# A five-layer gated graph network on one core: the first eight steps of four queues written out in a new order

## The chip, the cores and the metric

One NeuronCore of a Trainium2 chip runs the kernel; the metric is the time of one execution in microseconds on the device. The kernel before was timed in three runs: median 376.16 us (376.09 to 376.35).

## The reference, cut to what matters

64 graphs of 128 nodes with 128 features, 5 layers, float32. `w_ih` and `w_hh` (384 x 128 each) and their biases are shared by the layers; `weight[l]` is 128 x 128.

```
h = relu(layernorm(x))                    # over the features, eps 1e-5
A = (adj != 0)
for l in range(5):
    m   = h @ weight[l]
    agg = A^T m                           # per graph
    gi, gh = agg @ w_ih.T + b_ih, h @ w_hh.T + b_hh
    r = sigmoid(gi_r + gh_r); z = sigmoid(gi_z + gh_z)
    n = tanh(gi_n + r * gh_n)
    h = (1 - z) * n + z * h
out = x + h * mask
```

## The kernel before, in words

**Tiling.** Four graphs form a group of 512 columns; there are 16 groups. A group in a layer is an item (g, l), and `item_order` puts the 80 items in one fixed order, a group's layers at least four items apart. It begins (0,0) (1,0) (2,0) (3,0) (4,0) (0,1) (5,0) (1,1) (2,1) (6,0) (0,2), so the first five steps bring five groups in. The steps 0 to 79 are the items in that order. Each float32 operand of a product is split into a high and a low half in float16 (tiles with `_hl`, and `nat0`, `nat`), and a product is made of three matmuls (`product`, L365).

**Entering.** SP loads x and the adjacency of a group (L257, L260). VectorE takes the mean and variance (`statistics`, L611), POOL the root (`root_of_variance`, L831: a small operation, a power of 128 x 4, and two more small ones for groups in `ACT_NORMS`, L121). The group is normalised into the one bank `ps_x`, on ACT (`act_normalise`, L464) or on VectorE (`normalise`, L623). ACT makes the high half (`nat_high`, L473), VectorE the low one (`nat_low`, L632), the bank is then free for the next group, and SP turns both halves with a transposing transfer (`turn_h0`, L269). POOL adds them to float32 h0 (`h0`, L850). `edge_matrix` (L606) makes A in float16 on VectorE.

**A step k on TensorE** (L449 to L457) is `from_h(k)` (three products in this order: z, r, hn), `aggregate(k + 1)` into the one bank `ps_agg`, and `from_agg(k)` (r, in, z). The r product of `from_h(k)` waits for `sigmoid_r(k - 1)`, the hn product for `rhn(k - 1)`, the aggregate for `agg_low(k - 1)` of the bank's earlier content, for the edges, and for nat: in layer 0 `nat_low`, later the transposing transfer of the state that comes back (`turn_h`, L274). The `in` product waits for `pre_n(k - 1)`. Step 0 also waits for the low half of w_hh (`whh_lo_ready`) and the copies `v_copy` (L533), `from_agg` for `v_low`.

**The other engines in a step:** ACT `agg_high` (L480), `sigmoid_r` (L484), `sigmoid_z` (L489), `tanh` (L495), which waits for `update(k - 2)`, and `h_high` (L527); VectorE `agg_low` (L638), `rhn` (L643), `pre_n` (L651), `zdiff` (L657); POOL `difference` (L855), `update` (L863), `h_low` (L869). A step's chain is: r, rhn, pre_n, tanh, difference, zdiff, update, h_high, h_low, and SP's `turn_h`.

**What sets the order.** Every engine runs its instructions in program order and stands at the first one whose semaphore is not there yet. The order of each queue is written by hand before the loop over steps (ACT L548 to L574, VectorE L762 to L783, POOL L876 to L891, SP L321 to L334) and by the loop after it (ACT L575, VectorE L784, POOL L898), where lists such as `norm_step` and `stat_step` (L203 to L207) say at which step a group's work comes. SP's queue is a plan sorted by due times (L313 to L335). Nothing is decided while the kernel runs.

## Time and profile before

| | |
|---|---|
| median of three runs | 376.16 us |
| the profiled execution, its time | 376.26 us |
| its span in the trace | 374.4 us |
| TensorE busy | 360.3 us, 96% |
| POOL busy | 312.8 us, 84% |
| VectorE busy | 304.7 us, 81% |
| ACT busy | 284.3 us, 76% |
| mean granted TensorE clock | 0.994 |

The span is what the trace covers; the profiled execution's own time has 1.9 us more around it. Times in the rows are from the span's start. TensorE's matmuls overlap, so a row's duration is longer than the distance to the next one; its pace is read from the starts.

### The profile page before, as it was taken

Reading aid. Unit: us, or ns where it says so; the run is one execution under the profiler, and the core shown is the slowest. Engines: PE = TensorE matmul, PEld = TensorE weight load, DVE = VectorE, ACT = ScalarE, POOL = GpSimd, SP = SyncE. Lnnn points to the kernel's source line nnn. Section 1 sums busy time; section 2 is a strip of 40 time slices with the busy share of each in tenths; the row PEclk is TensorE's granted clock in tenths of the full one; section 3 lists DMA queues with packets and bytes.
Section 4 is the critical chain, followed back from the end, with each engine's and each line's share of the span. In section 5 each row is a group of like instructions: output and inputs, shape, how many; then the busy total and the mean of one; then the engine's idle time right before and its main releaser. Section 6 shows DMA issues by size and latency. Waiting matters only on the chain.

```text
span 374.4 us, 6508 instructions
## 1 busy us (share of the span) xinstructions
PE 360.3 (96%) x2144; PEld 184.8 (49%) x2144; DVE 304.7 (81%) x603; ACT 284.3 (76%) x436; POOL 312.8 (84%) x287
## 2 busy tenths in 40 slices
PE   7899999999999999999999999999999999999991
PEld 5444455455555545555555555555555555555440
DVE  4999888888778998989879897798756868677896
ACT  3996687888878778787887878788788786878653
POOL 3669999999899898899898998898798687878663
PEclk9999999999999999999999999999999999999997
DMA  7767925576665373764816837447183338644242
GB/s 217 169 142 170 146 44 86 100 168 102 129 61 102 76 129 60 142 115 112 140 31 131 124 57 125 45 64 134 26 131 71 52 63 120 106 86 75 47 72 89
DMA packets 163776, 37.98 MB, mean 101 GB/s; under 512 B 144928, under 2 KB 163616, under 8 KB 163744
## 3 DMA queue, kind: packets, MB, share of 16 engines
q1 hardware_dynamic: 162640, 36.79, 54.1%
q10 hardware_dynamic: 1104, 0.79, 0.7%
q8 instruction: 17, 0.28, 0.3%
q14 instruction: 15, 0.12, 0.1%
HBM read 12.40 MB, written 4.19 MB: 44 GB/s over the span
## 4 chain that ended last, share of the span: by engine, by line
PE 76%; DVE 10%; POOL 5%; ACT 3%; issue 3%; DMA 1%; DVEq 0%; SPq 0%; ACTq 0%; POOLq 0%
PE ps_r L369 8%; PE ps_r L368 8%; PE ps_r L367 8%; PE ps_z L369 7%; PE ps_z L367 7%; PE ps_z L368 7%; PE ps_agg L362 4%; PE ps_agg L361 4%; PE ps_hn L367 4%; PE ps_hn L369 4%; PE ps_hn L368 4%; PE ps_in L369 4%; PE ps_in L367 4%; PE ps_in L368 4%; DVE t L648 2%
## 5 line engine op out<-in xcount | busy, mean ns | idle before, releaser
L866 POOL TENSOR_TENSOR hT<-n,d 128x512 f32<-128x512 f32 x79 | 100.8, 1276 | 37.1 <-DVE d L660 37.1
L860 POOL TENSOR_TENSOR d<-hT,n 128x512 f32<-128x512 f32 x79 | 102.0, 1291 | 2.9 <-ACT n L499 2.9
L499 ACT ACTIVATE n<-t,bih,unscale 128x512 f32<-128x512 f32 x79 | 64.2, 813 | 31.4 <-DVE t L654 31.4
L640 DVE TENSOR_TENSOR agg_hl<-ps_agg,agg_hl 128x512 f16<-128x512 f32 x80 | 54.8, 685 | 39.6 <-ACT agg_hl L482 39.1
L873 POOL TENSOR_TENSOR hT_hl<-hT,hT_hl 128x512 f16<-128x512 f32 x64 | 74.2, 1159 | 3.9 <-ACT hT_hl L531 3.7
L492 ACT ACTIVATE ps_z<-ps_z,bsum,unscale 128x512 f32<-128x512 f32 x79 | 59.2, 749 | 7.5 <-PE ps_z L369 7.0
L486 ACT ACTIVATE r<-ps_r,bsum,unscale 128x512 f32<-128x512 f32 x79 | 61.5, 779 | 4.2
L648 DVE SCALAR_TENSOR_TENSOR t<-ps_hn,bhn,r 128x512 f32<-128x512 f32 x79 | 59.0, 747 | 6.3 <-ACT r L486 4.0
L482 ACT CAST agg_hl<-ps_agg 128x512 f16<-128x512 f32 x80 | 46.6, 582 | 23.0 <-PE ps_agg L362 22.8
L654 DVE TENSOR_TENSOR t<-ps_in,t 128x512 f32<-128x512 f32 x79 | 54.7, 692 | 8.6 <-DVE t L648 0.5
L660 DVE TENSOR_TENSOR d<-ps_z,d 128x512 f32<-128x512 f32 x79 | 53.9, 682 | 3.5 <-POOL d L860 3.3
L531 ACT CAST hT_hl<-hT 128x512 f16<-128x512 f32 x64 | 39.0, 610 | 10.4 <-POOL hT L866 10.3
L361 PE MATMUL ps_agg<-edges,nat 128*128 128x128 f16 x320 | 44.3, 219 | 0.8 <-DVE agg_hl L640 0.7
L362 PE MATMUL ps_agg<-edges,nat 128*128 128x128 f16 x320 | 44.3, 219 | 0.0
L361 PEld LDWEIGHTS ps_agg<-edges,nat 128*128 128x128 f16 x320 | 31.3, 98 | 10.6 <-issue 1.4
L362 PEld LDWEIGHTS ps_agg<-edges,nat 128*128 128x128 f16 x320 | 31.3, 98 | 9.2
L367 PE MATMUL ps_hn<-hT_hl,whh_hl 128*128 128x512 f16 x80 | 30.4, 380 | 1.3 <-DVE t L648 1.3
L367 PE MATMUL ps_z<-hT_hl,whh_hl 128*128 128x512 f16 x80 | 30.3, 379 | 1.3 <-DMA hT_hl<-nat 1.3
L367 PE MATMUL ps_r<-hT_hl,whh_hl 128*128 128x512 f16 x80 | 30.3, 379 | 0.3 <-ACT r L486 0.3
L368 PE MATMUL ps_r<-hT_hl,whh_hl 128*128 128x512 f16 x80 | 30.3, 379 | 0.0
L369 PE MATMUL ps_r<-hT_hl,whh_hl 128*128 128x512 f16 x80 | 30.3, 379 | 0.0
L368 PE MATMUL ps_hn<-hT_hl,whh_hl 128*128 128x512 f16 x80 | 30.3, 379 | 0.0
(116 smaller groups left out, 699.0 us busy)
## 6 DMA issues: line engine op xcount, KB each, us to landing
x_in<-in_x SPq DMA_DIRECT2D x16, 256.0 KB, 3.3
adj_in<-in_adj SPq DMA_DIRECT2D x16, 256.0 KB, 3.8
x_block<-in_x SPq DMA_DIRECT2D x48, 64.0 KB, 2.4
out<-x_block SPq DMA_DIRECT2D x48, 64.0 KB, 2.0
nat<-hT_hl SPq DMA_TRANSPOSE x64, 3.3
out<-x_in SPq DMA_DIRECT2D x2, 256.0 KB, 2.4
wt<-in_weight_t ACTq DMA_DIRECT2D x1, 320.0 KB, 5.1
hT_hl<-nat SPq DMA_TRANSPOSE x16, 3.2
```

The costliest lines, as they stand in the source:

```text
L361: nc.tensor.matmul(graph(ps_agg, b), src[:, b, :], graph(edges[g], b), start=True, stop=False)
L362: last = nc.tensor.matmul(graph(ps_agg, b), src[:, GRAPHS + b, :], graph(edges[g], b), start=False, stop=True)
L367: nc.tensor.matmul(ps[:, :], w_hi, hl[:, HI, :], start=start, stop=False)
L368: nc.tensor.matmul(ps[:, :], w_lo, hl[:, HI, :], start=False, stop=False)
L369: return nc.tensor.matmul(ps[:, :], w_hi, hl[:, LO, :], start=False, stop=stop)
L486: nc.scalar.activation(r_sb[k % 2][:, :], ps_r[:, :], ACT.Sigmoid, bias=bsum[:, 0:1], scale=unscale[:, 0:1]).then_inc(r_ready, 1)
L492: nc.scalar.activation(z[:, :], z[:, :], ACT.Sigmoid, bias=bsum[:, 1:2], scale=unscale[:, 0:1]).then_inc(z_ready, 1)
L499: nc.scalar.activation(n_sb[k % 2][:, :], t_sb[k % 2][:, :], ACT.Tanh, bias=bih[:, 2:3], scale=unscale[:, 0:1]).then_inc(n_ready, 1)
L648: nc.vector.scalar_tensor_tensor(out=t_sb[k % 2][:, :], in0=ps_hn[:, :], scalar=bhn[:, 0:1], in1=r_sb[k % 2][:, :], op0=ALU.add, op1=ALU.m ...
L860: nc.gpsimd.tensor_tensor(d_sb[k % 2][:, :], hT[g][:, :], n_sb[k % 2][:, :], ALU.subtract).then_inc(diff_ready, 1)
L866: nc.gpsimd.tensor_tensor(hT[g][:, :], n_sb[k % 2][:, :], d_sb[k % 2][:, :], ALU.add).then_inc(h_ready, 1)
L873: nc.gpsimd.tensor_tensor(hT_hl[g][:, LO, :], hT[g][:, :], hT_hl[g][:, HI, :], ALU.subtract).then_inc(h_lo_ready, 1)
```

## The change

- Group 4 joins the groups that ACT normalises (`ACT_NORMS`), so POOL's root of group 4 has its two more small operations.
- The order of ACT, VectorE and POOL for steps 0 to 7 (`RAMP = 8`) is written out in full; the loops start at step 8 and are the same from there, with the cases of the first steps gone. One instruction of step 7, the high half of v of layer 2, is moved into the written part.
- ACT: `act_normalise(1)` and `nat_high(1)` stand ahead of `v_copy(4)` and `v_high(0)`; `sigmoid_r(0)` ahead of group 3; group 4 is normalised between `agg_high(2)` and `sigmoid_z(0)`; later `h_high` is no longer always ahead of `sigmoid_z` and `tanh`. The waits for `unscale` and the biases go into `sigmoid_r(0)`; `v_high` has a wait of its own for `scale`.
- VectorE: `edge_matrix(0)` ahead of `nat_low(0)`; `nat_low(1)` ahead of `statistics(3)`; `agg_low(0)` ahead of `v_low(0)`; `edge_matrix(2)` ahead of `v_low(1)`, `nat_low(2)` and `statistics(4)`; `rhn` ahead of the next `agg_low` in steps 0, 1 and 3.
- POOL: `h0(2)` ahead of `difference(0)`; `root_of_variance(5)` and `h0(3)` ahead of `update(0)`; some differences ahead of the update of the step before.
- SP: the adjacency of group 1 ahead of `turn_h0(0)`; x of group 6 ahead of `turn_h0(4)`; the rest of the plan keeps its order.

The diff, cut to the changed lines and their neighbours:

```diff
@@ -118,7 +118,7 @@

-        ACT_NORMS = (1, 2, 3)
+        ACT_NORMS = (1, 2, 3, 4)
         DVE_NORMS = [g for g in range(G) if g not in ACT_NORMS]
@@ -200,11 +200,7 @@

-        stat_step = [-1, -1, -1, -1, -1, 1] + [stat_of[g] for g in range(FIRST_GROUPS, G)]
-        norm_step = [-1, -1, -1, 0, 0, 2] + [norm_of[g] for g in range(FIRST_GROUPS, G)]
-        nat_hi_step = [-1, -1, -1, 0, 1, 3] + [norm_of[g] + 1 for g in range(FIRST_GROUPS, G)]
-        nat_lo_step = [-1, -1, -1, 0, 1, 3] + [norm_of[g] + 1 for g in range(FIRST_GROUPS, G)]
-        edge_step = [-1, -1, -1, -1, -1, 3] + [norm_of[g] + 1 for g in range(FIRST_GROUPS, G)]
+        RAMP = 8
         LATE_V = {2: 8, 3: 13, 4: 18}
@@ -220,10 +216,10 @@

-        holders = [("norm", g) for g in range(G) if norm_step[g] < 0]
+        holders = [("norm", g) for g in range(FIRST_GROUPS)]
         for step in range(ITEMS + 3):
             holders += [("out", k) for k in LEAVING if k + 2 == step and k not in (LAST, LAST - 2)]
-            holders += [("norm", g) for g in range(G) if norm_step[g] == step]
+            holders += [("norm", g) for g in range(FIRST_GROUPS, G) if norm_of[g] == step]

@@ -316,22 +312,28 @@
             plan += [(max(k + 2.4, nxt - 2.5), 1, turn_h, k) for nxt, k in comes_back]
-            plan += [(max(nat_lo_step[g], -0.5) + (0.7 if g < FIRST_GROUPS else 1.7), 0, turn_h0, g) for g in range(2, G)]
-            plan += [(max(FIRST_AT[g] - 14, 2.0 if g < 7 else 2.6), 2, load, g) for g in range(FIRST_GROUPS, G)]
+            plan += [(3.7, 0, turn_h0, 5)]
+            plan += [(norm_of[g] + 2.7, 0, turn_h0, g) for g in range(FIRST_GROUPS, G)]
+            plan += [(max(FIRST_AT[g] - 14, 2.6), 2, load, g) for g in range(FIRST_GROUPS + 1, G)]
             load_x(0)
...
             load_x(3)
+            load_adj(1)
             turn_h0(0)
-            load_adj(1)
             load_x(4)
...
             load(5)
+            turn_h0(2)
+            turn_h0(3)
+            load_x(6)
+            turn_h0(4)
+            load_adj(6)
             for _, _, do, which in sorted(plan, key=lambda p: p[:2]):
@@ -482,6 +484,9 @@
             def sigmoid_r(k):
+                if k == 0:
+                    act.wait_ge(unscale_ready, 1)
+                    act.wait_ge(bias_ready, 1)
                 act.wait_ge(r_done, k + 1)
@@ -535,6 +540,7 @@
             def v_high(layer):
+                act.wait_ge(scale_ready, 1)
                 if layer in LATE_V:
@@ -560,25 +566,67 @@
             v_copy(3)
-            v_copy(4)
+            act_normalise(1)
             act.wait_ge(scale_ready, 1)
             nc.scalar.activation(whh_hl[:, HI, :], whh[:, :], ACT.Copy, scale=scale[:, 0:1]).then_inc(whh_hi_ready, 1)
+            nat_high(1)
+            v_copy(4)
             v_high(0)
-            act_normalise(1)
-            nat_high(1)
             agg_high(0)
+            act_normalise(2)
             v_high(1)
-            act_normalise(2)
             nat_high(2)
-            act.wait_ge(unscale_ready, 1)
-            act.wait_ge(bias_ready, 1)
-            for step in range(ITEMS):
+            agg_high(1)
+            sigmoid_r(0)
+            act_normalise(3)
+            nat_high(3)
+            v_high(2)
+            tanh(0)
+            sigmoid_r(1)
+            agg_high(2)
+            act_normalise(4)
+            sigmoid_z(0)
+            nat_high(4)
+            agg_high(3)
+            sigmoid_r(2)
+            tanh(1)
+            sigmoid_z(1)
+            h_high(0)
+            tanh(2)
+            sigmoid_z(2)
+            agg_high(4)
+            sigmoid_r(3)
+            h_high(1)
+            nat_high(5)
+            tanh(3)
+            agg_high(5)
+            sigmoid_r(4)
+            sigmoid_z(3)
+            tanh(4)
+            h_high(2)
+            sigmoid_z(4)
+            agg_high(6)
+            sigmoid_r(5)
+            h_high(3)
+            sigmoid_z(5)
+            tanh(5)
+            nat_high(6)
+            agg_high(7)
+            sigmoid_r(6)
+            h_high(4)
+            sigmoid_z(6)
+            tanh(6)
+            agg_high(8)
+            sigmoid_r(7)
+            h_high(5)
+            sigmoid_z(7)
+            tanh(7)
+            for step in range(RAMP, ITEMS):
                 if step + 1 < ITEMS:
...
                     sigmoid_r(step)
-                if 0 <= step - 2 < ITEMS:
-                    h_high(step - 2)
+                h_high(step - 2)
                 if step == LAST:
@@ -586,19 +634,15 @@
                     mask_left()
-                for g in ACT_NORMS:
-                    if norm_step[g] == step:
-                        act_normalise(g)
-                        nat_high(g)
                 if step < LAST:
                     sigmoid_z(step)
-                for g in DVE_NORMS:
-                    if nat_hi_step[g] == step:
+                for g in range(FIRST_GROUPS, G):
+                    if norm_of[g] + 1 == step:
                         nat_high(g)
...
                 for layer, at in LATE_V.items():
-                    if at == step + 1:
+                    if at == step + 1 > RAMP:
                         v_high(layer)
@@ -759,29 +803,76 @@

+            def whh_low():
+                dve.wait_ge(whh_hi_ready, 1)
+                nc.vector.scalar_tensor_tensor(out=whh_hl[:, LO, :], in0=whh[:, :], scalar=scale[:, 0:1],
+                                               in1=whh_hl[:, HI, :], op0=ALU.mult, op1=ALU.subtract).then_inc(whh_lo_ready, 1)
+
             nc.vector.memset(ones[:, :], 1.0).then_inc(ones_ready, 1)
...
             weight_bound()
+            edge_matrix(0)
             nat_low(0)
-            edge_matrix(0)
             weight_scale()
             statistics(2)
-            dve.wait_ge(whh_hi_ready, 1)
-            nc.vector.scalar_tensor_tensor(out=whh_hl[:, LO, :], in0=whh[:, :], scalar=scale[:, 0:1],
-                                           in1=whh_hl[:, HI, :], op0=ALU.mult, op1=ALU.subtract).then_inc(whh_lo_ready, 1)
+            weight_unscale()
+            edge_matrix(1)
+            whh_low()
+            nat_low(1)
+            statistics(3)
+            agg_low(0)
             v_low(0)
-            weight_unscale()
-            statistics(3)
-            nat_low(1)
-            edge_matrix(1)
-            agg_low(0)
+            edge_matrix(2)
             v_low(1)
+            nat_low(2)
             statistics(4)
-            nat_low(2)
-            edge_matrix(2)
-            for step in range(ITEMS):
+            rhn(0)
+            agg_low(1)
+            pre_n(0)
+            nat_low(3)
+            statistics(5)
+            rhn(1)
+            agg_low(2)
+            edge_matrix(3)
+            edge_matrix(4)
+            pre_n(1)
+            zdiff(0)
+            nat_low(4)
+            agg_low(3)
+            rhn(2)
+            pre_n(2)
+            normalise(5)
+            zdiff(1)
+            statistics(6)
+            rhn(3)
+            agg_low(4)
+            pre_n(3)
+            edge_matrix(5)
+            zdiff(2)
+            nat_low(5)
+            agg_low(5)
+            rhn(4)
+            pre_n(4)
+            statistics(7)
+            zdiff(3)
+            agg_low(6)
+            rhn(5)
+            pre_n(5)
+            normalise(6)
+            zdiff(4)
+            agg_low(7)
+            rhn(6)
+            nat_low(6)
+            pre_n(6)
+            zdiff(5)
+            edge_matrix(6)
+            agg_low(8)
+            rhn(7)
+            pre_n(7)
+            zdiff(6)
+            for step in range(RAMP, ITEMS):
                 if step + 1 < ITEMS:
@@ -799,10 +890,10 @@
                     pre_n(step)
-                if 1 <= step < LAST - 1:
+                if step < LAST - 1:
                     zdiff(step - 1)
                 for g in range(FIRST_GROUPS, G):
-                    if nat_lo_step[g] == step:
+                    if norm_of[g] + 1 == step:
                         nat_low(g)
@@ -811,19 +902,12 @@
                     result(step - 3)
-                if step == 0:
-                    edge_matrix(3)
-                for g in range(FIRST_GROUPS):
-                    if nat_lo_step[g] == step:
-                        nat_low(g)
-                if step == 0:
-                    edge_matrix(4)
-                for g in range(G):
-                    if norm_step[g] == step and g in DVE_NORMS:
+                for g in range(FIRST_GROUPS, G):
+                    if norm_of[g] == step:
                         normalise(g)
-                    if edge_step[g] == step:
+                    if norm_of[g] + 1 == step:
                         edge_matrix(g)
-                    if stat_step[g] == step:
+                    if stat_of[g] == step:
                         statistics(g)
@@ -887,30 +971,55 @@
             h0(0)
+            h0(1)
             root_of_variance(4)
-            h0(1)
+            h0(2)
+            difference(0)
+            root_of_variance(5)
+            h0(3)
+            update(0)
+            difference(1)
+            h_low(0)
+            difference(2)
+            update(1)
+            root_of_variance(6)
+            h_low(1)
+            h0(4)
+            update(2)
+            difference(3)
+            difference(4)
+            update(3)
+            h_low(2)
+            h0(5)
+            difference(5)
+            update(4)
+            h_low(3)
+            h_low(4)
+            update(5)
+            difference(6)
+            h_low(5)
+            update(6)
+            difference(7)
+            h_low(6)
+            root_of_variance(7)
             def add_left(i):
...

-            for step in range(ITEMS):
-                if step >= 1:
-                    update(step - 1)
+            for step in range(RAMP, ITEMS):
+                update(step - 1)
                 if step < LAST:
...
                     add_left(1)
-                if step == 1:
-                    root_of_variance(5)
-                if step >= 1:
-                    h_low(step - 1)
-                for g in range(G):
-                    if g >= 2 and FIRST_AT[g] == step + (2 if g <= 5 else 1):
+                h_low(step - 1)
+                for g in range(FIRST_GROUPS, G):
+                    if FIRST_AT[g] == step + 1:
                         h0(g)
-                    if stat_step[g] == step and g >= FIRST_GROUPS:
+                    if stat_of[g] == step:
                         root_of_variance(g)
...

```

## Rows read from the trace of the kernel before

**Rows 1.** One row per stretch: busy us of each engine, granted clock, DMA share, GB/s

```profile
13.70:50.00 36.30, 33.94 (x200) 16.23 (x201) 33.51 (x86) 28.34 (x50) 31.44 (x35) 1.00 0.77 159
50.00:360.00 310.00, 309.69 (x1856) 157.39 (x1855) 252.57 (x451) 242.75 (x358) 270.57 (x232) 1.00 0.53 92
```

**Rows 2.** What TensorE's matmuls waited for, 13.7 to 50 us: total, times, longest

```profile
PE ps_z L367 <- DMA hT_hl<-nat: 1.3, 2, 1.1
PE ps_hn L367 <- DVE t L648: 1.0, 2, 0.6
PE ps_agg L361 <- DVE agg_hl L640: 0.7, 1, 0.7
PE ps_r L367 <- ACT r L486: 0.3, 1, 0.3
```

**Rows 3.** Timeline of TensorE: start, duration, engine, line, operation

```profile
13.74 0.39 PE L367 MATMUL ps_z<-hT_hl,whh_hl 128*128 128x512 f16 x1 [1.09 <-DMA hT_hl<-nat]
...
19.37 0.39 PE L367 MATMUL ps_z<-hT_hl,whh_hl 128*128 128x512 f16 x1 [0.24 <-DMA hT_hl<-nat]
...
23.71 0.38 PE L367 MATMUL ps_z<-hT_hl,whh_hl 128*128 128x512 f16 x1
...
28.04 0.38 PE L367 MATMUL ps_z<-hT_hl,whh_hl 128*128 128x512 f16 x1
...
35.11 0.22 PE L361 MATMUL ps_agg<-edges,nat 128*128 128x128 f16 x1
...
51.73 0.38 PE L367 MATMUL ps_z<-hT_hl,whh_hl 128*128 128x512 f16 x1
```

**Rows 4.** Timeline of VectorE, 10 to 50 us

```profile
12.36 0.58 DVE L772 SCALAR_TENSOR_TENSOR whh_hl<-whh,scale,whh_hl 128x384 f16<-128x384 f32 x1
...
15.41 0.42 DVE L608 TENSOR_SCALAR edges<-adj_in 128x512 f16<-128x512 f32 x1
15.74 0.68 DVE L640 TENSOR_TENSOR agg_hl<-ps_agg,agg_hl 128x512 f16<-128x512 f32 x1
...
19.58 0.74 DVE L648 SCALAR_TENSOR_TENSOR t<-ps_hn,bhn,r 128x512 f32<-128x512 f32 x1
...
36.30 1.15 DVE L608 TENSOR_SCALAR edges<-adj_in 128x512 f16<-128x512 f32 x1
```

**Rows 5.** Timeline of ACT, 11 to 50 us

```profile
11.28 0.62 ACT L565 ACTIVATE whh_hl<-whh,scale 128x384 f16<-128x384 f32 x1 [0.41 <-DVE scale L752]
...
12.26 1.60 ACT L469 ACTIVATE ps_x<-x_in,shift,rstd 128x128 f32<-128x128 f32 x4
...
39.87 0.62 ACT L531 CAST hT_hl<-hT 128x512 f16<-128x512 f32 x1 [2.49 <-POOL hT L866]
```

**Rows 6.** From issue to landing: adjacency 1 (issued at 11.88), then x 4 (at 12.49)

```profile
DMA to landing us min/median/max: 3.1/3.1/3.1
...
DMA to landing us min/median/max: 4.4/4.4/4.4
```

**Rows 7.** Timeline of POOL, 12 to 50 us

```profile
12.53 0.47 POOL L834 TENSOR_SCALAR var_eps<-moment 128x4 f32<-128x4 f32 x1 [2.29 <-DVE moment L620]
...
15.28 1.01 POOL L839 TENSOR_TENSOR rstd<-var_eps,minus_half 128x4 f32<-128x4 f32 x1
...
16.69 1.15 POOL L852 TENSOR_TENSOR hT<-hT_hl 128x512 f32<-128x512 f16 x1
...
22.57 1.27 POOL L860 TENSOR_TENSOR d<-hT,n 128x512 f32<-128x512 f32 x1 [1.91 <-ACT n L499]
...
26.37 1.27 POOL L866 TENSOR_TENSOR hT<-n,d 128x512 f32<-128x512 f32 x1 [1.42 <-DVE d L660]
...
30.21 1.16 POOL L873 TENSOR_TENSOR hT_hl<-hT,hT_hl 128x512 f16<-128x512 f32 x1
...
36.01 1.15 POOL L852 TENSOR_TENSOR hT<-hT_hl 128x512 f32<-128x512 f16 x1
```

**Rows 8.** All 16 transposing transfers of the entering groups: from issue to landing

```profile
DMA to landing us min/median/max: 3.0/3.2/4.2
```

## The prediction, made before the changed kernel was run

> **What bounds the kernel.** I read the busy time by stretch first. From 50 to 360 us TensorE is busy 309.69 of 310.00 us at granted clock 1.00, so it is the bound there and has nothing to give; from 13.7 to 50 us it is busy 33.94 of 36.30 us [rows 1]. What TensorE waited for in that ramp comes next: 1.3 us for the transposing transfers that bring h0 of groups 0 and 1, 1.0 us for VectorE's r*hn (twice), 0.7 us for agg_low(0), 0.3 us for sigmoid_r [rows 2]. Third, its timeline gives the scale. An undisturbed step takes 28.04 - 23.71 = 4.33 us, so one third of a from_h is 0.65 us, a from_h or from_agg 1.94 us and an aggregate 0.44 us. From the first product (13.74) to step 8 (51.73) pass 37.99 us where eight steps need 34.64: 3.35 us are lost, all the change can get behind the first product. Of it 1.25 us lie behind aggregate(5) at 35.11, since that aggregate, from_agg(4) and three steps need 15.37 us and take 16.62 [rows 3]. Whatever TensorE is ahead at step 8 should reach the end, as nothing makes it wait afterwards and no code from step 8 on is changed. Its margins there are those of POOL, so I follow POOL as well.
>
> **Method.** I take each engine's queue in the new order and give each instruction the duration that it has now, less the 0.08 us by which neighbours overlap (15.41 + 0.42 is 15.83, the next starts at 15.74) [rows 4], with 0.06 us for a wait on another engine. The sum is made against the profiled execution, 376.26 us, which is 0.10 us above the median of 376.16.
>
> **The start, before the first product.** edge_matrix(0) now fills the 0.16 us in which VectorE waited for nat_high(0), and pushes nat_low(0) and so the first transposing transfer back by 0.08 us: first product at 13.82. On ACT, act_normalise(1) (1.60 us) moves ahead of whh's high half [rows 5]; it waits for nat_low(0) at 10.54, so whh_high starts at 12.1 instead of 11.28 and whh_low at 12.75 instead of 12.36, ready at 13.33. That and v_copy(4), moved back to 13.1, are hidden behind the transfer, with half a microsecond to spare; beyond that each would cost one for one. The scale_ready wait in v_high and the moved unscale waits are over long before: nothing. nat_low(1) ends at 13.91 instead of 15.50, agg_low(0) at 15.71 instead of 16.42. That takes most of the 0.7 us wait away: aggregate(1) at 15.8, and from_agg(0) at 16.36, since v_low(0) (now behind agg_low(0)) ends at 16.24.
>
> **Steps 0 and 1, where the forecast turns.** VectorE without new waits would reach rhn(0) at 18.8: it is at 19.58 now [rows 4], loses agg_low(1) in front (0.6) and the 0.16 of idle. But edge_matrix(2) has moved ahead of v_low(1), nat_low(2) and statistics(4), and VectorE comes to it at 16.16. Its adjacency is issued at about 12.57, the second load behind the first transposing transfer, as adjacency 1 has gone ahead of that. The load in second place now, x of group 4, took 4.4 us, the first one 3.1 [rows 6]: landing at 15.7 to 16.97. I take 16.97, the row of the same place; a later one up to 18.0 would give the same, as follows. Meanwhile statistics(3) ends at 15.11 (now 14.92: nat_low(1) and edge_matrix(1) in front, v_low(0) gone), so POOL begins h0(0) at 16.88 instead of 16.69, a hair before the load lands.
>
> What that means stands in two rows. edge_matrix takes 0.42 us at 15.41 but 1.15 us at 36.30, where h0(4) runs on POOL from 36.01 to 37.16: it ends 0.29 us behind POOL's end. And POOL's little operation at 12.53 took 0.47 us, until whh_low was done [rows 4, 7]. So the two shut each other out. edge_matrix(2) then ends at 18.3 instead of 16.6, and all behind it moves by 1.7 us: v_low(1) 18.83, nat_low(2) 19.41, rhn(0) 20.53 to 21.27. TensorE starts from_h(1) at 18.89 (now 19.37), but its third part waits for rhn(0) until 21.33, where it starts at 19.37 + 1.30 = 20.67 now. Step 1 thus gives back more than was won: step 2 starts at 24.36 against 23.71, 0.65 us behind. Group 1's transposing transfer, issued at 13.94 behind two loads, may take the 4.2 us at most that any took [rows 8]: 18.1, hidden.
>
> The Trainium skill, page "SBUF — State Buffer", section "SBUF: two separate sides", has the pair of ports held by whichever operation came first for the whole of its instruction, a power on POOL too. Here edge_matrix(1) at 15.41 ran in 0.42 us inside rstd's power (15.28 to 16.29) [rows 4, 7], so for those tiny powers the measurement decides against it; what the rule would give is the third rival.
>
> **Steps 1 to 4.** VectorE's list is dense (rhn, agg_low, pre_n, nat_low, statistics, zdiff) but no longer holds the 1.3 us of normalise(4); ACT takes 1.53 us for it, between agg_high(2) and sigmoid_z(0), which only zdiff(0) awaits. edge_matrix(3) meets difference(0) and is held until that ends, 26.1, in time for aggregate(3) at 26.3. TensorE runs on: aggregate(5) would be reached at 34.95. It needs the state of group 0 back, a chain in POOL's queue: h0(2) waits for its transfer (issued 19.44, landing 23.4), then difference(0), root(5), h0(3), update(0), difference(1), h_low(0): 23.4 + 1.15 + 1.23 + 1.5 + 1.12 + 1.23 + 1.23 + 1.16 = 32.0 (root(5) with 0.25 for the lock) [rows 7], and 3.2 of transfer: aggregate(5) at 35.25 against 35.11. In h_low(0)'s terms: 30.9 for 30.21 now, as h0(3) and root(5), moved ahead of update(0), eat what difference(1) and h0(2) no longer stand behind [rows 7].
>
> **Steps 5 to 8.** Now ACT stands 2.49 us before h_high(2) at 39.87, waiting for update(2), with sigmoid_z(4), tanh(4) and the next two conversions behind it [rows 5]; TensorE waits for the sigmoid_r and rhn that follow. In the new order agg_high(5), sigmoid_r(4) and sigmoid_z(3) come before that wait, and edge_matrix(5) at 35.1 falls on a power of POOL, so it takes 0.42 for 1.15. I get rhn(4) at 37.5, update(2) at 37.95 to 39.2, sigmoid_r(5) done at 42.45 when TensorE asks at 42.6. Steps 5 and 6 lose nothing, steps 7 and 8 some 0.1 us at each of three waits: 0.3 for 1.25 us. Step 8 starts at 35.25 + 15.37 + 0.3 = 50.9 against 51.73: 0.83 us ahead. SP's moves (x 6 ahead of turn_h0(4), adjacency 1 ahead of turn_h0(0)) start loads earlier and hide.
>
> **Sum:** 376.26 - 0.83 = 375.43 in the profiled execution, **375.3 us** by the median. 0.2% or 0.75 us is about what a measurement of this kernel can tell from no change.
>
> **Rivals.**
> 1. *The adjacency of group 2 lands before 16.85* (its lower bound is 15.7), so edge_matrix(2) comes ahead of h0(0). Then rhn(0) starts at 19.16, step 2 at 23.0, the group's transfer lands at 22.1, h_low(0) ends at 30.8, aggregate(5) runs at 34.07 and step 8 starts at 34.07 + 15.37 + 0.2 = 49.64, 2.1 us ahead: 374.1 us. For it: one load less queues behind it than behind the one whose 4.4 us I took. Chance 0.30.
> 2. *The ramp is only reshuffled:* the losses behind aggregate(5) stay at 1.25 us, since tanh(4), h_high(2) and all behind them on ACT still wait for update(2). Then 376.26 + 0.14 is 376.3 by the median. Against it is sigmoid_r(5) at 42.45, which is in time by only 0.2 us; for it, that POOL is filled from 26 us on with as much work as before. Chance 0.17.
> 3. *Powers hold the ports:* whh_low, with two inputs in SBUF, waits for rstd(2)'s power until 13.56; first product at 14.2, yet POOL's h0(0) is pushed past edge_matrix(2), rhn(0) comes at 19.85, aggregate(5) at 34.6, step 8 at 50.2: 374.7 us. The row at 15.41 speaks against it. Chance 0.04. This is what the page's rule would make of the kernel.
> 4. *Slower: difference(0) queues behind h0(2)* on POOL, where it stood free before and POOL idled 1.91 us for tanh(0) [rows 7]. Every microsecond by which group 2's transposing transfer lands after 23.4 moves difference(0), update(0), h_low(0) and aggregate(5) one for one. With rival 2's losses and a landing at 24.3 (4.9 us after issue) it gives 377.2; alone it decides for slower from a landing at 25.0. The longest of 16 took 4.2 [rows 8]. Chance 0.11.
> My forecast has the remaining 0.38.
>
> **Range and chances.** My case lies at a gain of 0.83 with some 0.3 either way, so a third of its chance (0.13) falls within 0.2%. Faster: 0.30 + 0.04 + 0.25 = 0.59. Within 0.2%: 0.13 + 0.17 = 0.30. Slower: 0.11. The range runs from 374.0, just below rival 1, to 376.5, just above rival 2, and leaves out the slow case and the tails. The forecast case alone has 375.0 to 375.6.
>
> **What the new profile would show.** Right: edge_matrix(2) at 1 us or more beside h0(0); rhn(0) later than 20; TensorE's wait for aggregate(5) on the transfer of group 0; few waits after 40 us; step 8 near 50.9. Wrong: edge_matrix(2) in 0.42 us, a first product later than 13.9, TensorE waiting after 52 us (POOL's margin gone), or from_h(1) waiting for v_low(1) beyond 19.

## The result and the profile after

The changed kernel takes 374.09 us (median of 4 runs, 373.77 to 374.37) against 376.25 us before (4 runs): ratio 0.994, 95% interval 0.9929 to 0.9952, so faster by 2.16 us. The forecast was 375.3 us. A gain was forecast and came, but not in that size: 0.83 us forecast, 2.16 us measured. The measured time lies where rival 1 put it (374.1). The profiled execution took 374.01 us with a span of 372.2 us.

The same stretches as in [rows 1] (columns as there, of the changed kernel):

```profile
13.70:50.00 36.30, 36.01 (x210) 17.10 (x211) 33.84 (x91) 31.50 (x57) 33.57 (x39) 1.00 0.73 152
50.00:360.00 310.00, 309.50 (x1857) 157.47 (x1855) 251.94 (x444) 241.79 (x355) 269.79 (x231) 1.00 0.53 93
```

TensorE is busy 36.01 of the 36.30 us of the ramp where it was 33.94: 2.07 us more, about the gain. From 50 to 360 us it is busy 0.19 us less, to which the text comes back below. What is left of its waits from 13 to 60 us, to be held against [rows 2]:

```profile
PE ps_z L369 <- DMA hT_hl<-nat: 1.4, 1, 1.4
PE ps_agg L363 <- DMA nat<-hT_hl: 0.2, 1, 0.2
```

The waits for r*hn, agg_low(0) and sigmoid_r are gone from this view; what stands is the wait for the first transposing transfer and 0.2 us at aggregate(5). Smaller gaps do not show in it: steps 6 and 7 take 4.51 and 4.63 us where an undisturbed step takes 4.33. The starts on TensorE's timeline that answer to [rows 3]:

```profile
13.73 0.38 PE L369 MATMUL ps_z<-hT_hl,whh_hl 128*128 128x512 f16 x1 [1.37 <-DMA hT_hl<-nat]
...
18.40 0.39 PE L369 MATMUL ps_z<-hT_hl,whh_hl 128*128 128x512 f16 x1
...
22.77 0.38 PE L369 MATMUL ps_z<-hT_hl,whh_hl 128*128 128x512 f16 x1
...
27.15 0.38 PE L369 MATMUL ps_z<-hT_hl,whh_hl 128*128 128x512 f16 x1
...
33.76 0.23 PE L363 MATMUL ps_agg<-edges,nat 128*128 128x128 f16 x1 [0.17 <-DMA nat<-hT_hl]
...
49.63 0.38 PE L369 MATMUL ps_z<-hT_hl,whh_hl 128*128 128x512 f16 x1
```

The first product starts at 13.73 (13.74 before), step 1 at 18.40 (19.37), step 2 at 22.77 (23.71), step 3 at 27.15 (28.04), aggregate(5) at 33.76 (35.11), step 8 at 49.63 (51.73). So 0.97 us are won ahead of step 1 and kept, 0.4 us more by aggregate(5) and 0.75 us behind it: 2.10 us at step 8.

The lead does not stay at 2.10 us. The first products of steps 12 and 13, before and then after:

```profile
69.05 0.38 PE L367 MATMUL ps_z<-hT_hl,whh_hl 128*128 128x512 f16 x1
...
73.48 0.38 PE L367 MATMUL ps_z<-hT_hl,whh_hl 128*128 128x512 f16 x1
```

```profile
66.96 0.38 PE L369 MATMUL ps_z<-hT_hl,whh_hl 128*128 128x512 f16 x1
...
71.66 0.38 PE L369 MATMUL ps_z<-hT_hl,whh_hl 128*128 128x512 f16 x1
```

Step 12 takes 4.43 us before and 4.70 after, so at step 13 the lead is 1.82 us, and it is 1.82 us still at step 79. In the changed kernel TensorE waits in step 12 for rhn(12), which in both kernels stands behind an edge matrix that took 1.39 us. VectorE, before and then after:

```profile
69.64 0.73 DVE L648 SCALAR_TENSOR_TENSOR t<-ps_hn,bhn,r 128x512 f32<-128x512 f32 x1
```

```profile
65.90 1.39 DVE L652 TENSOR_SCALAR edges<-adj_in 128x512 f16<-128x512 f32 x1
...
67.82 0.73 DVE L692 SCALAR_TENSOR_TENSOR t<-ps_hn,bhn,r 128x512 f32<-128x512 f32 x1
```

VectorE is ahead by only 1.82 us there, and TensorE is cut back to that. Between the two profiled executions' times lie 2.25 us. The other 0.4 us come at the very end: from the first product of step 79 to the end of the span pass 14.0 us before and 13.7 after. Among the traces of the experiments below it is 14.1 us in experiments 3 and 5 and 13.5 to 13.8 in all others; whether the change has a part in it is not shown.

Now VectorE in the ramp, which answers to [rows 4]:

```profile
12.78 0.64 DVE L808 SCALAR_TENSOR_TENSOR whh_hl<-whh,scale,whh_hl 128x384 f16<-128x384 f32 x1
...
16.25 0.43 DVE L652 TENSOR_SCALAR edges<-adj_in 128x512 f16<-128x512 f32 x1
...
18.92 0.72 DVE L692 SCALAR_TENSOR_TENSOR t<-ps_hn,bhn,r 128x512 f32<-128x512 f32 x1
...
23.77 1.23 DVE L652 TENSOR_SCALAR edges<-adj_in 128x512 f16<-128x512 f32 x2
```

and POOL, which answers to [rows 7]:

```profile
12.81 1.02 POOL L923 TENSOR_TENSOR rstd<-var_eps,minus_half 128x4 f32<-128x4 f32 x1
...
15.58 1.14 POOL L923 TENSOR_TENSOR rstd<-var_eps,minus_half 128x4 f32<-128x4 f32 x1
...
17.02 1.15 POOL L936 TENSOR_TENSOR hT<-hT_hl 128x512 f32<-128x512 f16 x1
...
22.00 1.15 POOL L936 TENSOR_TENSOR hT<-hT_hl 128x512 f32<-128x512 f16 x1 [0.60 <-DMA hT_hl<-nat]
...
26.95 1.27 POOL L950 TENSOR_TENSOR hT<-n,d 128x512 f32<-128x512 f32 x1
...
29.41 1.15 POOL L957 TENSOR_TENSOR hT_hl<-hT,hT_hl 128x512 f16<-128x512 f32 x1
```

At 16.25 edge_matrix(2) runs in 0.43 us; POOL starts h0(0) only at 17.02. The forecast had it held until 18.3. From there rhn(0) is at 18.92 where the forecast had 20.53. At 23.77 two edge matrices take 1.23 us together, while difference(0) is on POOL (23.11 to 24.38). The load that edge_matrix(2) needs, adjacency 2, was issued at 12.50; from issue to landing:

```profile
DMA to landing us min/median/max: 3.7/3.7/3.7
```

12.50 + 3.7 is 16.2, a hair before VectorE comes to it, and 0.8 us before POOL's h0(0). On ACT, tanh(4) now is what waits for update(2), where h_high(2) did at 39.87 [rows 5]:

```profile
37.96 0.81 ACT L504 ACTIVATE n<-t,bih,unscale 128x512 f32<-128x512 f32 x1 [1.29 <-POOL hT L950]
```

### The profile page after: what moved, and what is told of

The parts are those of the page before. It is cut to its first block, busy times and chain, and to the rows that moved or that the text cites. A ratio compares the mean times of both kernels' runs of the same rounds, so it can differ in the third digit from the quotient of the medians.

```text
span 372.2 us, 6517 instructions
## 1 busy us (share of the span) xinstructions
PE 360.4 (97%) x2144; PEld 184.7 (50%) x2144; DVE 302.8 (81%) x599; ACT 286.1 (77%) x440; POOL 313.6 (84%) x289
## 4 chain that ended last, share of the span: by engine, by line
PE 72%; POOL 11%; DVE 8%; issue 3%; DMA 3%; ACT 2%; DVEq 0%; SPq 0%; ACTq 0%; POOLq 0%
PE ps_r L371 7%; PE ps_r L369 7%; PE ps_r L370 7%; PE ps_z L371 7%; PE ps_z L369 7%; PE ps_z L370 7%; PE ps_agg L363 4%; PE ps_agg L364 4%; PE ps_hn L369 4%; PE ps_hn L371 4%; PE ps_hn L370 4%; PE ps_in L371 4%; PE ps_in L370 4%; PE ps_in L369 4%; POOL d L944 4%
## 5 line engine op out<-in xcount | busy, mean ns | idle before, releaser
L369 PE MATMUL ps_z<-hT_hl,whh_hl 128*128 128x512 f16 x80 | 30.3, 379 | 1.4 <-DMA hT_hl<-nat 1.4
L369 PE MATMUL ps_hn<-hT_hl,whh_hl 128*128 128x512 f16 x80 | 30.4, 380 | 0.5 <-DVE t L692 0.5
L369 PE MATMUL ps_r<-hT_hl,whh_hl 128*128 128x512 f16 x80 | 30.3, 379 | 0.0
L370 PE MATMUL ps_z<-hT_hl,whh_hl 128*128 128x512 f16 x80 | 30.3, 379 | 0.0
L371 PE MATMUL ps_z<-hT_hl,whh_hl 128*128 128x512 f16 x80 | 30.3, 379 | 0.0
L370 PE MATMUL ps_r<-hT_hl,whh_hl 128*128 128x512 f16 x80 | 30.3, 379 | 0.0
```

Of the source, the lines that this page charges most:

```text
L369: nc.tensor.matmul(ps[:, :], w_hi, hl[:, HI, :], start=start, stop=False)
L370: nc.tensor.matmul(ps[:, :], w_lo, hl[:, HI, :], start=False, stop=False)
L371: return nc.tensor.matmul(ps[:, :], w_hi, hl[:, LO, :], start=False, stop=stop)
```

## The experiments

All ran beside the kernel before, whose median was 376.21 us beside experiments 1 and 3 to 5, 376.37 beside 2, 6, 8 and 9, and 376.28 beside 7 and 10 to 12. Where they are edits of the changed kernel, the number to hold them against is 374.1 us.

**1. Is the chain of the forecast right, given its late load?** The third load takes the place of the second:

```diff
             load_x(4)
-            load_adj(2)
             load_adj(3)
+            load_adj(2)
```

> The changed kernel with the adjacency of group 3 issued ahead of that of group 2. Theory L (my forecast's chain, with the start that now was measured): group 2's adjacency lands about 0.7 to 1.2 us later, near 17.3, after POOL has begun h0(0) at 17.0; edge_matrix(2) is held until 18.4 and takes 1.1 us or more, rhn(0) starts at 20.5 or later instead of 18.9, step 8 starts some 1.2 us later than at 49.6, and the time is 375.2 us. Rival S (slack takes it up): edge_matrix(2) is held as well, but the queues behind have room and step 8 is less than 0.4 us later: 374.1 to 374.5 us. Rival N (no lock for this pair of operations): edge_matrix(2) takes 0.45 us when the load has landed and the time is 374.2 to 374.6 us.

Measured: 375.35 us (10 runs, 374.92 to 375.79), ratio 0.9974 (0.9965 to 0.9983). VectorE, POOL and TensorE's step 8:

```profile
17.57 1.03 DVE L652 TENSOR_SCALAR edges<-adj_in 128x512 f16<-128x512 f32 x1 [1.09 <-DMA adj_in<-in_adj]
```

```profile
17.16 1.15 POOL L936 TENSOR_TENSOR hT<-hT_hl 128x512 f32<-128x512 f16 x1
```

```profile
51.15 0.38 PE L369 MATMUL ps_z<-hT_hl,whh_hl 128*128 128x512 f16 x1
```

edge_matrix(2) waits 1.09 us for the load, is then shut out by h0(0) until that ends at 18.31, and ends at 18.60, 0.29 us behind it. Step 8 starts at 51.15, 1.5 us later than at 49.63; 0.17 us of that is there at the first product. Theory L holds: nothing takes the delay up, and the time is the 375.3 us of the forecast. The load landed later than the 16.97 of the forecast, but within the 18.0 up to which it said the outcome is the same, and rhn(0) (20.83 for 20.53) and aggregate(5) (35.28 for 35.25) came where it had them. So the forecast's conditional part was about right; its condition was not met.

**2. Is it the queue or the transfers?** The late load stays, and edge_matrix(2) moves out of the way:

```diff
             load_x(4)
-            load_adj(2)
             load_adj(3)
+            load_adj(2)
...
-            edge_matrix(2)
             v_low(1)
...
             rhn(0)
             agg_low(1)
+            edge_matrix(2)
```

> As the run with group 2's adjacency issued last, but edge_matrix(2) moved from ahead of v_low(1) to behind agg_low(1), where at 19.9 us POOL should be between h0(1) and root(4). Theory H (what the late load cost was VectorE's queue standing behind it and being shut out by h0(0)): edge_matrix(2) takes 0.42 us, rhn(0) starts at 18.6 and the whole 1.2 us comes back: 374.0 to 374.5 us, though the load is as late as there. Rival B (the later load shifts the other transfers, above all group 1's transposing transfer, and those cost the time): 374.9 to 375.4 us.

Measured: 374.32 us (374.20 to 374.96), ratio 0.9952 (0.9941 to 0.9964). edge_matrix(2) in VectorE's timeline:

```profile
20.00 0.42 DVE L652 TENSOR_SCALAR edges<-adj_in 128x512 f16<-128x512 f32 x1
```

0.42 us behind h0(1), where POOL is in the small operations of root(4), and all but 0.2 us is back with the load as late as in experiment 1. Theory H holds: the price was VectorE's queue standing behind one instruction.

**3. Group 4 back on VectorE.**

```diff
-        ACT_NORMS = (1, 2, 3, 4)
+        ACT_NORMS = (1, 2, 3)
...
             agg_high(2)
-            act_normalise(4)
...
             edge_matrix(4)
+            normalise(4)
```

> The changed kernel with group 4 normalised on VectorE again, behind edge_matrix(4), as before. Theory L: VectorE is full from step 1 to step 4, so 1.3 us more on it push pre_n(1) past 26.2, and zdiff(0), rhn(2) and POOL's update(0) by about 0.7 to 1.2 us; aggregate(5) waits for the state of group 0 that much longer; time 374.8 to 375.3 us. Rival S: ACT is relieved by 1.5 us in the same stretch and the loss is made good by step 8: within 0.3 us of 374.1.

Measured: 375.41 us (375.00 to 375.86), ratio 0.9979 (0.9970 to 0.9988). TensorE has a wait that was not there, for pre_n(1):

```profile
PE ps_in L369 <- DVE t L697: 0.9, 1, 0.9
```

and step 8 starts at 50.54, 0.9 us later. The 1.3 us on VectorE cost 1.3 us by the medians, just above the expected range: theory L, not S. What the prediction did not cost as a term of its own is worth over half of the gain.

**4. POOL's order of before.** The 32 calls of POOL's list in the order of before:

```diff
             h0(0)
-            h0(1)
             root_of_variance(4)
-            h0(2)
+            h0(1)
             difference(0)
-            root_of_variance(5)
-            h0(3)
+            h0(2)
             update(0)
             difference(1)
+            root_of_variance(5)
             h_low(0)
+            h0(3)
...
```

> The changed kernel with POOL's queue in the order of before (update of a step ahead of the next difference, root(5) and h0(3) behind update(0)). Theory P (POOL's order carries part of the gain): root(5) comes at 29 instead of 24.5, normalise(5) on VectorE waits for it until about 30 where it started at 28.8, rhn(3) is a microsecond late and so is the hn product of step 4; h_low(0) ends 0.6 us later; time 375.0 to 375.6 us. Rival F (the gain is in the front and in the orders of ACT and VectorE alone): within 0.3 us of 374.1.

Measured: 376.59 us (376.25 to 377.13), ratio 1.0012 (1.0003 to 1.0021): 2.5 us slower than the changed kernel, twice what theory P gave. In VectorE's timeline normalise(5) waits for POOL's root, as P said:

```profile
30.55 1.35 DVE L672 TENSOR_SCALAR ps_x<-x_in,moment,rstd 128x128 f32<-128x128 f32 x4 [1.71 <-POOL rstd L923]
```

Step 8 starts at 52.0, 2.4 us later than in the changed kernel: 0.3 us come ahead of step 1 (group 1's transposing transfer, which POOL's order does not touch, took 4.7 us instead of 4.3), 0.9 in step 3, where from_h(4) waits for the zdiff(1) behind that normalise(5), and 1.1 in steps 5 and 6, where tanh(4) and h_high(2) on ACT again wait for an update(2) at 38.96 instead of 36.59.

**5. Only the front.** The kernel before, with all ahead of step 0 as in the change (ACT, VectorE, adjacency 1 on SP), the loops from step 0 on untouched:

```diff
...
             v_copy(3)
-            v_copy(4)
+            act_normalise(1)
             act.wait_ge(scale_ready, 1)
...
-            nat_low(0)
             edge_matrix(0)
+            nat_low(0)
...
+            edge_matrix(2)
             v_low(1)
-            statistics(4)
             nat_low(2)
-            edge_matrix(2)
+            statistics(4)
             for step in range(ITEMS):
```

> The kernel before, with only what stands ahead of step 0 in the new order on ACT, VectorE and SP (act_normalise(1) ahead of the high half of w_hh, edge matrices and nat_low(1) early, adjacency 1 ahead of the first transposing transfer). Theory C (the chain through POOL decides): step 1 starts at 18.4 as in the changed kernel, 1.0 us earlier than before, but the rest is given back where aggregate(5) waits for group 0 (35.1 before) and at steps 5 and 6: time 375.4 to 376.0 us. Rival F (the front is all): the 1.0 us stays and more, 374.1 to 375.2 us. Rival Z: POOL, in its old order, takes nothing from an earlier front: 376.1 to 376.4 us.

Measured: 377.33 us (377.24 to 377.45), ratio 1.0031 (1.0019 to 1.0043): slower than before, which none of the three theories had. Step 1 does start at 18.65, 0.7 us early. But then VectorE and POOL meet (VectorE first):

```profile
20.76 0.84 DVE L608 TENSOR_SCALAR edges<-adj_in 128x512 f16<-128x512 f32 x1
...
22.13 1.20 DVE L608 TENSOR_SCALAR edges<-adj_in 128x512 f16<-128x512 f32 x1
```

```profile
20.17 1.16 POOL L852 TENSOR_TENSOR hT<-hT_hl 128x512 f32<-128x512 f16 x1
21.77 1.27 POOL L860 TENSOR_TENSOR d<-hT,n 128x512 f32<-128x512 f32 x1 [0.45 <-ACT n L499]
23.00 1.34 POOL L852 TENSOR_TENSOR hT<-hT_hl 128x512 f32<-128x512 f16 x1
```

edge_matrix(3) and (4), 0.42 us each in the kernel before, take 0.84 and 1.20 us, since they now come while h0(1) and difference(0) are on POOL. VectorE is full there; the gain of the front is gone by rhn(1), which starts at 25.10 instead of 24.16, and step 8 starts 0.9 us later than before. An early front with the old order behind it is worth less than nothing.

**6. Edge matrices 3 and 4 out of POOL's way.**

```diff
             nat_low(3)
+            edge_matrix(3)
+            edge_matrix(4)
             statistics(5)
             rhn(1)
             agg_low(2)
-            edge_matrix(3)
-            edge_matrix(4)
```

> The changed kernel with edge_matrix(3) and (4) ahead of statistics(5), where POOL idles for 0.6 us before h0(2), instead of behind agg_low(2), where they took 1.23 us for the two behind h0(2) and difference(0). Theory K (the lock costs VectorE 0.4 us here, and VectorE decides in steps 2 to 4): they take 0.8 us together, but rhn(1) is 0.8 us later and just in time; step 8 is 0.0 to 0.4 us earlier, time 373.7 to 374.1. Rival P (POOL's chain decides aggregate(5), VectorE has room): within 0.15 us of 374.1. Rival R (rhn(1) comes too late for the hn product of step 2): 374.3 us or more.

Measured: 374.15 us (374.03 to 375.06), ratio 0.9951 (0.9939 to 0.9963): rival P, no gain. **7.** The same together with edge_matrix(2) behind agg_low(1), without the late load:

> The changed kernel with edge_matrix(2) behind agg_low(1) and edge_matrix(3) and (4) ahead of statistics(5), all three where POOL should be idle or in small powers. Theory M (after the change nothing more is to be had from VectorE here; the margin against a late load is what one gets): 373.9 to 374.3 us. Rival K (the two locks together still cost): 373.5 to 373.8 us.

Measured: 374.57 us (374.08 to 375.05), ratio 0.9955 (0.9943 to 0.9967), and the two take

```profile
21.56 0.75 DVE L652 TENSOR_SCALAR edges<-adj_in 128x512 f16<-128x512 f32 x2
```

0.75 us for 1.23, while step 8 starts at 49.70. Not better than the changed kernel, if anything 0.3 us above theory M's range; the intervals overlap. VectorE no longer decides in these steps.

**8. h0(3) behind h_low(0).**

```diff
             root_of_variance(5)
-            h0(3)
             update(0)
             difference(1)
             h_low(0)
+            h0(3)
             difference(2)
```

> The changed kernel with h0(3) moved from ahead of update(0) to behind h_low(0) on POOL. Theory G (gaps on POOL cost, as it is full from 22 us on): update(0) starts 0.7 us earlier, group 0's state is back by 33.2 and aggregate(5) does not wait, but POOL idles about 0.5 us waiting for zdiff(0) and h_high(0), update(1) and all behind it come that much later, and it ends within 0.3 us of 374.1 or slower. Rival E (the wait for group 0 at aggregate(5) is what is left to gain): 373.7 to 373.9 us.

Measured: 375.46 us (375.02 to 376.20), ratio 0.9976 (0.9966 to 0.9987). aggregate(5) indeed no longer waits (step 4 takes 4.34 us), but POOL idles 0.41 us ahead of update(0), update(1) starts at 32.97 instead of 31.76, and ACT stands for it and for update(2):

```profile
34.27 0.62 ACT L536 CAST hT_hl<-hT 128x512 f16<-128x512 f32 x1 [2.09 <-POOL hT L950]
...
39.42 0.81 ACT L504 ACTIVATE n<-t,bih,unscale 128x512 f32<-128x512 f32 x1 [1.53 <-POOL hT L950]
```

Step 4 is 0.34 us shorter than in the changed kernel, steps 5 and 6, at 4.96 and 5.04 us, are 1.16 us longer together: theory G in kind, more in size. Another 0.5 us are not h0(3)'s doing in this execution: group 1's transposing transfer took 4.9 us instead of 4.3, and step 1 started at 18.93 instead of 18.40.

**9. nat_high(6) behind sigmoid_r(6).**

```diff
-            nat_high(6)
             agg_high(7)
             sigmoid_r(6)
+            nat_high(6)
             h_high(4)
```

> The changed kernel with nat_high(6) on ACT behind agg_high(7) and sigmoid_r(6) instead of ahead of them. Theory A (what is lost at steps 6 and 7 is ACT handing over agg_high and sigmoid_r late): sigmoid_r(6) ends 0.5 us earlier, the waits of step 7 (0.3 us) go, time 373.7 to 373.9 us. Rival P (POOL's margin decides later, the same wait comes back further on): within 0.15 us of 374.1.

Measured: a median of 377.02 us, but a spread that no other kernel has: 373.98, 374.05, 374.64, then nine runs from 376.54 to 378.76 us; ratio 1.0013 (0.9987 to 1.0040). The profiled execution was one of 376.54. VectorE there, and POOL below it:

```profile
47.27 4.82 DVE L652 TENSOR_SCALAR edges<-adj_in 128x512 f16<-128x512 f32 x1
52.01 0.68 DVE L684 TENSOR_TENSOR agg_hl<-ps_agg,agg_hl 128x512 f16<-128x512 f32 x1
```

```profile
45.96 2.28 POOL L957 TENSOR_TENSOR hT_hl<-hT,hT_hl 128x512 f16<-128x512 f32 x2
48.19 1.27 POOL L950 TENSOR_TENSOR hT<-n,d 128x512 f32<-128x512 f32 x1
49.41 1.28 POOL L944 TENSOR_TENSOR d<-hT,n 128x512 f32<-128x512 f32 x1
50.64 1.16 POOL L957 TENSOR_TENSOR hT_hl<-hT,hT_hl 128x512 f16<-128x512 f32 x1
54.82 1.26 POOL L950 TENSOR_TENSOR hT<-n,d 128x512 f32<-128x512 f32 x1 [3.01 <-DVE d L704]
```

edge_matrix(6) starts at 47.27 and stands through h_low(4), update(5), difference(6) and h_low(5). It ends at 52.09, 0.29 us behind the end of h_low(5) at 51.80, when POOL itself has to wait for zdiff(6), which stands in VectorE's queue behind edge_matrix(6) (update(6) only at 54.82). TensorE waits in step 8 for rhn(8), which stands behind it too:

```profile
PE ps_hn L369 <- DVE t L692: 2.8, 1, 2.8
```

That fits the 2.5 us between this execution and the runs at 374.0; of those there is no trace. Step 7's waits are gone, as theory A said (step 8 starts at 49.10), but even the runs at 374.0 gained nothing, as rival P said.

**10. The same, with a possible wait of POOL behind it.**

```diff
             pre_n(6)
-            zdiff(5)
             edge_matrix(6)
+            zdiff(5)
```

> As the run with nat_high(6) behind sigmoid_r(6), whose times spread from 373.98 to 378.76 us and in whose trace edge_matrix(6) stood 4.8 us, through four POOL operations, until POOL itself had to wait for VectorE; but with edge_matrix(6) one place earlier, ahead of zdiff(5), for which POOL's update(5) waits. Theory W (an edge matrix that arrives while POOL has its next operations ready can lose the ports to each of them in turn, and only a wait of POOL for VectorE ends it): now POOL must wait for zdiff(5) after the operation in hand, so edge_matrix(6) takes at most 1.6 us, the spread closes to about 1 us and the median is 374.0 to 375.0 us. Rival V (the spread comes from elsewhere in that kernel, such as transfers landing at odd times): the spread stays at 2 us or more.

Measured: 375.00 us (374.17 to 375.97), ratio 0.9970 (0.9958 to 0.9981); edge_matrix(6):

```profile
47.19 0.71 DVE L652 TENSOR_SCALAR edges<-adj_in 128x512 f16<-128x512 f32 x1
```

0.71 us, and no run above 375.97, so the long tail of experiment 9 is gone, as theory W said. Its reason is not shown. In this execution, the fastest of the six, POOL did not have to wait for VectorE at all:

```profile
46.47 2.46 POOL L957 TENSOR_TENSOR hT_hl<-hT,hT_hl 128x512 f16<-128x512 f32 x2
48.88 1.27 POOL L950 TENSOR_TENSOR hT<-n,d 128x512 f32<-128x512 f32 x1
```

edge_matrix(6) met h_low(3), the first of the two, and went ahead of h_low(4), although h_high(4) on ACT, for which that one waits, was over at 47.15; zdiff(5) was then done before update(5) asked for it at 48.88. That a wait of POOL is what ends a long hold is seen in experiment 9 alone. The spread is 1.8 us where 1 was expected, and the median 0.9 us above the changed kernel; what makes the rest was not traced. The trace does speak for rival P of experiment 9: step 7 takes an undisturbed 4.33 us, 0.30 less than in the changed kernel, but step 12 takes 4.85 us instead of 4.70.

**11. ACT's order of before from step 0 on** (its 45 calls, from agg_high(1) to tanh(7), back to: agg_high, sigmoid_r, h_high, sigmoid_z, nat_high, tanh in each step).

```diff
...
             agg_high(5)
             sigmoid_r(4)
-            sigmoid_z(3)
-            tanh(4)
             h_high(2)
             sigmoid_z(4)
+            tanh(4)
             agg_high(6)
...
```

> The changed kernel with ACT's order from step 0 on as before (h_high ahead of sigmoid_z and tanh in every step, tanh(0) behind sigmoid_z(0)), group 4 still on ACT. Theory Q (each of the three orders is needed): tanh(4) stands behind h_high(2) and sigmoid_z(4), so difference(4) and POOL come 0.5 to 1.2 us later from there; 374.6 to 375.4 us. Rival F (ACT has room in the ramp, its order takes no part): within 0.2 us of 374.1.

Measured: 375.99 us (375.24 to 378.39), ratio 0.9995 (0.9982 to 1.0008): 1.9 us above the changed kernel, more than theory Q gave. POOL waits twice for a tanh, where it waited for none of them in the changed kernel:

```profile
40.57 1.27 POOL L944 TENSOR_TENSOR d<-hT,n 128x512 f32<-128x512 f32 x1 [0.89 <-ACT n L504]
...
45.89 1.26 POOL L944 TENSOR_TENSOR d<-hT,n 128x512 f32<-128x512 f32 x1 [0.59 <-ACT n L504]
```

In this execution (376.07 us) 0.4 us of the loss are not ACT's doing: group 1's transposing transfer took 4.7 us, and from the first product to step 1 pass 5.09 us instead of 4.67. By how much it varied in the other runs is not known, so the 1.9 us are only roughly the price of ACT's order.

**12. VectorE's order of before from step 0 on** (agg_low ahead of rhn, edge_matrix(3) and (4) in step 0, statistics(5) behind nat_low(4)).

```diff
-            rhn(0)
             agg_low(1)
+            rhn(0)
             pre_n(0)
+            edge_matrix(3)
             nat_low(3)
-            statistics(5)
+            edge_matrix(4)
+            agg_low(2)
             rhn(1)
...
```

> The changed kernel with VectorE's order from step 0 on as before (agg_low ahead of rhn, edge_matrix(3) and (4) in step 0, statistics(5) behind zdiff(0) and nat_low(4)). Theory Q: statistics(5) ends near 27.2 instead of 22.6, POOL's root(5), now ahead of h0(3) and update(0), stands for it, update(0) starts about 2.5 us later than at 26.95; 376.0 to 377.5 us. Rival F (POOL's new order does it alone): 374.0 to 374.8 us.

Measured: 378.79 us (378.68 to 379.15), ratio 1.0068 (1.0056 to 1.0080), the slowest of all. POOL stands for statistics(5):

```profile
28.44 0.19 POOL L918 TENSOR_SCALAR var_eps<-moment 128x4 f32<-128x4 f32 x1 [3.81 <-DVE moment L664]
```

3.81 us, with h0(3) and update(0) behind it; update(0) starts at 30.80 instead of 26.95, more than the 2.5 us of theory Q, and the time lies above its range: theory Q in kind, not in size.

## Why the prediction was wrong

**The step that failed is the landing of adjacency 2.** "I take 16.97, the row of the same place." The load took 3.7 us and not 4.4, and landed at 16.2. The range of 15.7 to 16.97 that the prediction itself gave for it straddled POOL's h0(0) at 16.88, so on 0.7 us of one transfer hung 1.2 us of the time; I took the upper end, with 0.38 against 0.30. It was not the luck of one execution: in the traces of the changed kernel and of all twelve experiments the load in this place took 3.3 to 3.7 us, where by the prediction's own times 4.3 would have been needed to land behind h0(0)'s start. In [rows 6] the two loads behind the same transfer took 3.1 and 4.4 us, and behind the one that took 4.4 stood two more, behind adjacency 2 only one: the argument named under rival 1. Whether that is the reason, or that the 4.4 us were a load of x and not of an adjacency, was not tested. Experiment 1 put the load on the late side of h0(0)'s start, with 375.35 us for the forecast's 375.3; experiment 2 showed that nearly the whole price was the place in VectorE's queue.

**The steps that held.** The first product is hidden behind the transfer (13.73 for 13.82; rival 3's hold of whh_low by a power did not come: whh_low ran from 12.78 in 0.64 us inside the power of 12.81 to 13.83). An edge matrix is held by POOL's large operations: seen in experiments 1, 5 and 9. Rival 1's walk came within about 0.3 us at each place it named: rhn(0) at 19.16 (18.92 measured), step 2 at 23.0 (22.77), h_low(0) ending at 30.8 (30.56), aggregate(5) at 34.07 (33.76). That step 8 at 49.64 (49.63) and 374.1 us (374.09) fit to the digit is luck, as the next paragraph shows.

**What was mis-sized without showing in the sum.** In the case that came, aggregate(5) was put at 34.07 and ran at 33.76, and from there to step 8 0.5 us are lost against an undisturbed pace (49.63 - 33.76 is 15.87 for 15.37), where I had 0.2. The two errors cancel. Also, the prediction said that whatever TensorE has at step 8 reaches the end, "as nothing makes it wait afterwards"; that failed, and TensorE waiting after 52 us was one of the prediction's own signs of being wrong. Of 2.10 us there 1.82 are left from step 13 on, since VectorE is ahead by no more, and only the 0.4 us at the very end bring the difference back to 2.25 us. And group 1's transposing transfer, taken at 4.2 us at most and hidden, took 4.3 us and landed just when TensorE came to it at 18.40. In the twelve experiments it took 4.1 to 4.9 us, and in experiments 4, 5, 8, 10 and 11 TensorE waited 0.2 to 0.4 us for it. The 0.75 us won behind aggregate(5) come with the new order of ACT and POOL, as the prediction said; but undone one at a time the orders of POOL, ACT and VectorE cost 2.5, 1.9 and 4.7 us, together four times the gain (with the reservation of experiment 11). They are not terms that add up: each was written for the others, and with the old order of one the new ones wait in new places. The prediction treated the change as one walk through all queues; that walk gave about the right number for either landing of the load, and no single part of it would have.

**Rivals 2 and 4** did not come. Group 2's transposing transfer, issued at 17.84, landed just ahead of 22.00, where POOL took it up after 0.6 us of waiting; rival 1 had it at 22.1, the forecast at 23.4. The experiments with one order undone show that rival 4's kind of loss (an instruction that waits at the head of POOL's queue) is real: experiment 12 has 3.81 us of it.

## What to carry to other kernels

Where two in-order queues run full side by side, a new order is worth only what the whole walk says, so walk all the queues at once; and look in that walk for the place where a fraction of a microsecond decides who comes first, since there the time has two values. The forecast should name both, and the row it is decided by should be one of the same kind of load with as many behind it. An instruction that waits for a load belongs behind the work that does not need it: experiment 2 did this at about no cost (374.32 us with the late load) and took 1 us of risk out. A VectorE operation that competes with POOL may be safer right ahead of one for which POOL has to wait: experiment 10 had no long tail, though its one trace does not show that wait at work. And a lead that one engine wins in a ramp reaches the end only as far as the engines that feed it have the same lead: here 1.82 of 2.10 us.

## What the runs showed of the hardware

A VectorE operation with a float32 source and a float16 target, both in SBUF, took 0.42 us alone and, where it met a large POOL operation, ended 0.29 us behind the end of that one: 18.60 for 18.31, and 52.09 for 51.80. What I had not expected is that it can lose to POOL several times over. In experiment 9 it stood 4.82 us, through the rest of one POOL operation and three whole ones that were ready behind it. In the changed kernel the same instruction met h_low(4) at 48.24 and took 0.51 us, and in experiment 10 it took 0.71 us and went ahead of a POOL operation that was ready; what decides whether it goes after the first POOL operation or later was not found. The Trainium skill's page "SBUF — State Buffer", section "Who interferes with whom", says that whoever issues first gets the shared pair for the whole instruction and the other fully blocks; that the edge matrices ended only behind the POOL operations (by 0.29 us) agrees with that, the four operations in a row go beyond what it says.

POOL's power of 128 x 4 elements did not hold the VectorE operations that met it: edge_matrix(2) ran in 0.43 us at 16.25 inside the power of 15.58, which itself took 1.14 us instead of 1.01, and whh_low in 0.64 us for 0.58.
